# Graph kernel on one core: scatter interleaved with gather tile by tile, target one-hots all loaded from memory, half of them made by ScalarE in the unpacking

## The diff under test

All eight target one-hots of a group are stored and loaded; `remake` is gone. In the edge passes TensorE takes a tile's six gather matmuls and then a tile's three scatter matmuls of the older group, eight times, after the waits of both. In the unpacking VectorE makes the target one-hots of the first four tiles; ScalarE makes those of the last four as relu(1 - (id - k)^2), by four squares into a buffer of one group and one relu, before it copies out the preceding group. The store waits for both, and the relu waits for the store of two groups ago. GpSimd no longer keeps the target numbers for later passes.

```diff
@@ -74,8 +74,6 @@
 CW = NP // CUTS
 NQ = TILES // QUAD
 RAW = 3
-KEEP = 5
-MADE = GT - KEEP
 TURNS = -(-W // 4)
 CTS = 4
...
@@ -113,7 +111,7 @@
         keyT = dram("keyT", (ET, EP))
         blkT = dram("blkT", (ET, EP), BF16)
         ohsD = dram("ohsD", (NG, P, 2 * GT * P), U8)
-        ohdD = dram("ohdD", (NG, P, KEEP * P), BF16)
+        ohdD = dram("ohdD", (NG, P, GT * P), BF16)
         maskD = dram("maskD", (W, P, NP))
         cntD = dram("cntD", (W, P, NP), U16)
...
@@ -253,13 +251,12 @@
         ohS = carve(2, GT, 2 * P, dt=BF16)
         ohD = carve(2, GT, P, dt=BF16)
         ohsT = carve(2, 2 * GT * P, dt=U8)
-        dstl = big[:, BIG - TILES // 2:].bitcast(BF16)
+        apart = carve(QUAD, P, dt=BF16)
         dq = carve(NQ, 2)
         dqr = carve(4 * U)
         dqj = carve(NQ)
         onesf = carve(P)
         total = carve(W)
-        assert carve.at[0] <= BIG - TILES // 2
         rowjunk = ps[:, 0:NP]
 
...
@@ -658,9 +653,10 @@
                 hold(sp)
                 sp.dma_start(ohsD[bass.ds(i, 1)].rearrange("o p f -> (o p) f"), ohsT[:, r % 2, :]).then_inc(unpacked_stored[r % 2], 16)
                 sp.wait_ge(hots_ready, i * 2 + 2)
+                sp.wait_ge(ohd_made, i + 1)
                 hold(sp)
                 sp.dma_start(ohdD[bass.ds(i, 1)].rearrange("o p f -> (o p) f"),
-                             ohD[:, r % 2, 0:KEEP, :].rearrange("p a b -> p (a b)")).then_inc(dst_stored[r % 2], 16)
+                             ohD[:, r % 2, :, :].rearrange("p a b -> p (a b)")).then_inc(dst_stored[r % 2], 16)
 
             v = starts(SP, 0, *SP_SHARE)
...
@@ -697,7 +693,7 @@
                 if not s.known or s.i >= RING:
                     sp.wait_ge(scattered, base + s.lag(RING).i + 2)
                     hold(sp)
-                sp.dma_start(hot[:, s.r:s.r + 2, 0:KEEP * P], ohdD[bass.ds(s.i, 2)].rearrange("g p f -> p g f")).then_inc(hot_loaded[s.r // 2], 16)
+                sp.dma_start(hot[:, s.r:s.r + 2, :], ohdD[bass.ds(s.i, 2)].rearrange("g p f -> p g f")).then_inc(hot_loaded[s.r // 2], 16)
 
             def load_pass(base, col):
...
@@ -826,9 +822,9 @@
                 pool.wait_ge(row_pooled[r], t * SOFT + SOFT)
                 if past(i, 2):
                     pool.wait_ge(hots_ready, i * 2 - 2)
+                    pool.wait_ge(squared, i * QUAD - QUAD)
                     hold(pool)
                 span = bass.ds(i * GT, GT)
-                pool.tensor_tensor(dstl[:, span], rowst[:, r, :, 1], valid[:, span], ALU.mult)
                 for k in range(2):
                     last = pool.tensor_tensor(idm[:, r % 2, k * GT:(k + 1) * GT], rowst[:, r, :, k], valid[:, span], ALU.mult)
...
@@ -947,6 +943,22 @@
             stage_ids(QT - 1, JB - 1)
             barrier(act, "sorted")
 
+            def half_hots(t, r):
+                i = t * U + r
+                act.wait_ge(ids_masked, i + 1)
+                if past(i, 1):
+                    act.wait_ge(ohd_made, i)
+                hold(act)
+                for m in range(QUAD):
+                    at = GT + QUAD + m
+                    act.activation(apart[:, m, :], iota1b[:, 0:P], ACT.Square, scale=-1.0, bias=idm[:, r % 2, at:at + 1]).then_inc(squared, 1)
+                if past(i, 2):
+                    act.wait_ge(half_done, i * 2 - 2)
+                    act.wait_ge(dst_stored[r % 2], t * 32 + 16 * (r // 2))
+                act.wait_ge(squared, i * QUAD + QUAD)
+                hold(act)
+                act.activation(ohD[:, r % 2, QUAD:GT, :], apart[:, :, :], ACT.Relu, scale=-1.0, bias=1.0).then_inc(ohd_made, 1)
+
             def keep(t, r):
                 i = t * U + r
...
@@ -972,15 +984,20 @@
             for r in range(RING):
                 load_ids(act, v, r, *ACT_SHARE, row_loaded)
             v = starts(SCALAR, 1, *ACT_SHARE)
+            half_hots(0, 0)
             for r in range(U):
                 more_ids(0, r, v)
+                half_hots(*chunk(0, r, 1))
                 keep(0, r)
             with act.Fori(1, TRIPS - 1) as t:
                 v = starts(SCALAR, t + 1, *ACT_SHARE)
                 for r in range(U):
                     more_ids(t, r, v)
+                    half_hots(*chunk(t, r, 1))
                     keep(t, r)
             for r in range(U):
+                if r + 1 < U:
+                    half_hots(TRIPS - 1, r + 1)
                 keep(TRIPS - 1, r)
             act.wait_ge(cmat_ready, 1)
...
@@ -1246,6 +1263,8 @@
                 i = t * U + r
                 for h in range(2):
                     pe.wait_ge(hots_ready, i * 2 + (h + 1))
+                    if h:
+                        pe.wait_ge(ohd_made, i + 1)
                     if past(i, 1):
                         pe.wait_ge(ohs_kept, i * 4 + (2 * h - 2))
...
@@ -1280,35 +1299,49 @@
                 for b in range(4):
                     pe.matmul(bank(b), zerob[:, :], zerob[:, 0:1].to_broadcast([P, 512]), start=True, stop=False, skip_group_check=True)
 
-            def gather(s, base, nth):
+            def gather_ready(g, base, nth):
+                pe.wait_ge(ohs_loaded[g.r // 2], (nth * TRIPS + g.t) * 16 + 16)
+                pe.wait_ge(sliced, base + g.i + 1)
+                if not g.known or g.i >= RING:
+                    pe.wait_ge(m_ready, base + g.lag(RING).i + 1)
+                hold(pe)
+
+            def gather(g, j):
+                q = j // QUAD
+                for k in range(2):
+                    at = ((q * 2 + k) * QUAD + j % QUAD) * P
+                    for c in range(3):
+                        last = pe.matmul(pG[g.r][:, j * D:(j + 1) * D], ohsR[:, g.r, at:at + P].bitcast(F8),
+                                         slices[:, g.r, q, (3 * k + c) * D:(3 * k + c + 1) * D],
+                                         start=(k + c == 0), stop=(k + c == 3))
+                return last
+
+            def scatter_ready(g, base, nth):
+                pe.wait_ge(lo_ready, base + g.i + 1)
+                pe.wait_ge(hot_loaded[g.r // 2], (nth * TRIPS + g.t) * 16 + 16)
+
+            def scatter(g, j, w):
+                for c in range(3):
+                    last = pe.matmul(pacc[:, bass.ds(w[j], D)], hot[:, g.r, j * P:(j + 1) * P], parts[:, g.r, c, j * D:(j + 1) * D],
+                                     start=False, stop=False, skip_group_check=True)
+                return last
+
+            def turn_over(s, w, base, nth):
+
+                to, of = s.lag(S_LAG), s.lag(G_LAG)
+                if s.live(S_LAG):
+                    scatter_ready(to, base, nth)
                 if s.live(G_LAG):
-                    g = s.lag(G_LAG)
-                    pe.wait_ge(ohs_loaded[g.r // 2], (nth * TRIPS + g.t) * 16 + 16)
-                    pe.wait_ge(sliced, base + g.i + 1)
-                    if not g.known or g.i >= RING:
-                        pe.wait_ge(m_ready, base + g.lag(RING).i + 1)
-                    hold(pe)
-                    for q in range(0, GT, QUAD):
-                        for j in range(q, q + QUAD):
-                            for k in range(2):
-                                at = ((q // QUAD * 2 + k) * QUAD + j - q) * P
-                                for c in range(3):
-                                    last = pe.matmul(pG[g.r][:, j * D:(j + 1) * D], ohsR[:, g.r, at:at + P].bitcast(F8),
-                                                     slices[:, g.r, q // QUAD, (3 * k + c) * D:(3 * k + c + 1) * D],
-                                                     start=(k + c == 0), stop=(k + c == 3))
-                    last.then_inc(gathered, 1)
-
-            def scatter(s, w, base, nth):
+                    gather_ready(of, base, nth)
+                for j in range(GT):
+                    if s.live(G_LAG):
+                        got = gather(of, j)
+                    if s.live(S_LAG):
+                        put = scatter(to, j, w)
+                if s.live(G_LAG):
+                    got.then_inc(gathered, 1)
                 if s.live(S_LAG):
-                    g = s.lag(S_LAG)
-                    pe.wait_ge(lo_ready, base + g.i + 1)
-                    pe.wait_ge(hot_made, base + g.i + 1)
-                    pe.wait_ge(hot_loaded[g.r // 2], (nth * TRIPS + g.t) * 16 + 16)
-                    for j in range(GT):
-                        for c in range(3):
-                            last = pe.matmul(pacc[:, bass.ds(w[j], D)], hot[:, g.r, j * P:(j + 1) * P], parts[:, g.r, c, j * D:(j + 1) * D],
-                                             start=False, stop=False, skip_group_check=True)
-                    last.then_inc(scattered, 1)
+                    put.then_inc(scattered, 1)
 
             with pe.Fori(0, LAYERS) as l:
...
@@ -1354,8 +1386,7 @@
                 def body(s):
                     if s.r % 2 == 0:
                         two[:] = blocks(PE, s.i)
-                    scatter(s, two[s.r % 2], base, nth)
-                    gather(s, base, nth)
```

(23 more changed lines are left out.)

## The program it belongs to

```python
# first layer, five rounds
h = leaky(x @ W1[l] + b1[l]) @ W2[l] + b2[l]
e = leaky(edge_attr @ We1[l] + be1[l]) @ We2[l] + be2[l]
msg = h[src] * e * dot_scale[l]
agg = jax.ops.segment_sum(msg, dst, num_segments=n)
out = x + agg * res_w[l]
x = layernorm(out) * ln_g[l] + ln_b[l]
# second layer: deg_out**-0.5 and deg_in**-0.5 around segment_sum(h[src], dst)
# third layer: two rounds of two-headed attention over the edges (q[dst], k[src], v[src])
# last layer
msgs = relu(node_inputs[src] + edge_inputs)
agg = jax.ops.segment_sum(msgs, dst, num_segments=3125)
# after every layer: x = layernorm(x + layer(x))
```

## The kernel as it stood

| what | value |
|---|---|
| time, median of 3 runs | 7844.31 us (7841.6 to 7846.52) |
| the profiled execution, its own time | 7817.12 us |
| its span | 7815.2 us |
| busy share of TensorE matmul, weight load | 80%, 64% |
| busy share of VectorE, ScalarE, GpSimd | 68%, 38%, 35% |
| mean DMA rate over the span | 140 GB/s |

### Profiler output for the unedited kernel

How to read it: one execution, slowest core, us unless ns; L and a number is a source line. 1 busy time by engine, 2 the same in 40 slices (tenths; PEclk the granted TensorE clock), 3 DMA queues, 4 the chain that set the end, 5 groups by cost and what they waited for, 6 DMA issues and landing times. The chain is left out here.

```text
span 7815.2 us, 276543 instructions
## 1 busy us (share of the span) xinstructions
PE 6285.5 (80%) x87510; PEld 5013.5 (64%) x87511; DVE 5308.1 (68%) x15345; ACT 2933.7 (38%) x5054; POOL 2771.1 (35%) x4280
## 2 busy tenths in 40 slices
PE   4888888846666588788788788788789998999887
PEld 3666666634444377677677677677776776777676
DVE  7555554579999777677677677677865554555677
ACT  2444444424444433333333333233653332333333
POOL 2666666643333144344344344344000000000343
PEclk9888888865555699899899899799768998999999
DMA  2666666622222577577577577577441111111576
GB/s 78 172 180 181 182 179 177 182 72 73 71 73 71 187 191 191 140 193 196 138 196 193 139 193 196 133 194 192 158 178 51 68 60 44 68 60 60 138 202 174
DMA packets 1403296, 1098.82 MB, mean 141 GB/s; under 512 B 1012406, under 2 KB 1171821, under 8 KB 1393467
## 3 DMA queue, kind: packets, MB, share of 16 engines
q1 hardware_dynamic: 887994, 797.65, 33.3%
q0 software_dynamic: 224768, 240.90, 12.7%
q10 hardware_dynamic: 290304, 57.05, 4.0%
HBM read 815.28 MB, written 278.78 MB: 140 GB/s over the span
## 5 line engine op out<-in xcount | busy, mean ns | idle before, releaser
L544 POOL DMA_DIRECT2D big<-rows x2592 | 1415.2, 546 | 3721.9 <-issue 2284.6
L1309 PE MATMUL ps<-big 128*128 128x64 bf16 x20736 | 1292.7, 198 | 377.7 <-issue 356.3
L1296 PE MATMUL ps<-big 128*128 128x64 bf16 x41472 | 1418.2, 196 | 100.2 <-DVE big L1783 57.5
L1296 PEld LDWEIGHTS ps<-big 128*128 128x128 fp8e4 x41472 | 1338.4, 100 | 175.4 <-issue 135.5
L1309 PEld LDWEIGHTS ps<-big 128*128 128x128 bf16 x20736 | 985.7, 99 | 643.9 <-issue 431.1
L814 POOL DMA_INDIRECT rows<-big x800 | 1022.9, 1279 | 606.3 <-issue 360.9
L1018 ACT CAST big<-big 128x512 bf16<-128x512 f32 x720 | 445.1, 618 | 1293.4 <-DVE big L1796 1230.4
L1796 DVE TENSOR_TENSOR big<-ps,big 128x512 f32<-128x512 f32 x720 | 497.8, 691 | 608.3 <-PE ps L1296 594.1
L1255 PE MATMUL ps<-identb,big 128*128 128x128 bf16 x2304 | 472.6, 308 | 359.9 <-DVE big L1684 353.6
L1573 DVE SCALAR_TENSOR_TENSOR big<-big 128x1000 f32<-128x1000 f32 (+1 forms) x300 | 359.5, 1198 | 579.1 <-ACT big L905 435.5
L1212 PEld LDWEIGHTS ps<-big 128*125 128x125 f32 (+1 forms) x4800 | 682.6, 212 | 101.5 <-issue 57.6
(11 more groups left out here) (263 smaller groups left out, 9350.4 us busy)
## 6 DMA issues: line engine op xcount, KB each, us to landing
big<-ohsD SPq DMA_DIRECT2D x432, 512.0 KB, 3.7
big<-ohdD SPq DMA_DIRECT2D x432, 320.0 KB, 4.1
big<-rows POOLq DMA_DIRECT2D x2592, 32.0 KB, 3.6
big<-rows SPq DMA_DIRECT2D x2592, 32.0 KB, 3.5
big<-maskD SPq DMA_DIRECT2D x50, 1600.0 KB, 6.7
big<-rows ACTq DMA_DIRECT2D x1728, 32.0 KB, 3.3
big<-keyT SPq DMA_DIRECT2D x100, 488.3 KB
maskD<-big SPq DMA_DIRECT2D x25, 1600.0 KB, 6.2
```

Of the source, the lines that this page charges most:

```text
L544: eng.dma_start(edge[:, s.r, j, :], rows[bass.ds(v[s.r * (hi - lo) + j - lo], P), col]).then_inc(landed[s.r], 16)
L1296: last = pe.matmul(pG[g.r][:, j * D:(j + 1) * D], ohsR[:, g.r, at:at + P].bitcast(F8), slices[:, g.r, q // QUAD, (3 * k + c) * D:(3 * k + ...
L1309: last = pe.matmul(pacc[:, bass.ds(w[j], D)], hot[:, g.r, j * P:(j + 1) * P], parts[:, g.r, c, j * D:(j + 1) * D], start=False, stop=False ...
```

## A guess before measuring

TensorE alone was to bound the edge passes after the change, and a loop through ScalarE and the store the unpacking: 7844 - 104 + 47 = 7787 us. Predicted was 7785 us, 8 times in 10 between 7620 and 7900 us.

## Measured

Run time went down by 3.6%.

| | before | after |
|---|---|---|
| time, median of 4 runs | 7845.42 us (7841.6 to 7849.61) | 7564.06 us (7556.68 to 7571.6) |
| span of the profiled execution | 7815.2 us | 7561.9 us |
| an edge pass, mean of a group in six passes | 3.49 us | 3.11 us |
| the unpacking, mean of a group | 5.98 us | 6.38 us |

The ratio is 0.9641, 95% interval [0.9625, 0.9658]: 281 us less. The last two rows are worked out from the trace, from the starts of the same VectorE instruction in every group (the subtraction that makes the third part of a message; the addition to the counts). The six passes visit 144 groups each: 864 visits at 0.374 us less are 323 us less. In the unpacking 144 groups at 0.404 us more are 58 us more: from its first addition to the counts to its last it took 861 us before and 919 after. The difference of the two spans is 253 us.

A forecast was written before the change was run, and what follows sets the result against it.

The forecast's parts named there:

- The step that failed: Edge passes: mixing slow scatter with fast gather matmuls hides a little of TensorE's issue time, by estimate 0.06 us a group.
- The far case: Edge passes: mixing hides half of the scatter's excess instead of a little, and the time nears 7650 us.
- the removed waits: Edge passes: TensorE's waits for VectorE go away with the compare, worth 3.2/56 = 0.06 us a group.
- larger loads land in time: Edge passes: loads of target one-hots grow from 320 to 512 KB for two groups and still land in time.
- The relief of VectorE: Edge passes: VectorE loses a 0.55 us compare in each of 864 group visits, saving waits worth 0.06 us a group.
- nearly full: Edge passes: TensorE and VectorE were both taken to be nearly full before the change.
- TensorE alone bound the pass: Edge passes: with the 0.55 us compare taken from VectorE, only TensorE limits the pass.
- The loop in the unpacking: Unpacking: ScalarE's copies, store, landing and relu close a cycle of 5.8 to 6.6 us, taken as 6.3; 47 us more.

## Looking back

### Why the prediction had the direction but a fifth of the gain

It forecast 57 us less (104 in the passes, given back in part by 47 in the unpacking); measured were 281 us less, below the range of 7620 to 7900 us.

**The main cause: TensorE's register work for the scatter's offsets went behind the gather.** A scatter matmul adds at an offset held in a register, and TensorE runs twelve register instructions for a group's 24 scatter matmuls. With all 24 in a row, three matmuls of a tile started within 66 ns and the next tile's came 151 to 213 ns after the first of them: a step took 1.48 us of scatter and 1.56 us of gather. Taken in turns with six gather matmuls, nine matmuls take 0.26 to 0.27 us, 29 ns each, and the step is 2.1 us. With this order alone, and everything else as before, the kernel took 7460.43 us, a ratio of 0.9501 [0.9476, 0.9526], and a group 3.01 us instead of 3.49: 864 x 0.475 = 410 us. With a fixed offset in the old order 24 scatter matmuls took 0.87 us instead of 1.49, so neither the 16-bit weights nor adding into one place made them slow; nor did the clock, granted in full (1.00) where the gaps were seen.

**The step that failed was the size of this term.** The prediction noted that a scatter matmul took 62 ns and a gather matmul 34 ns at equal width, and gave no reason; it put 0.06 us a group on hiding a little of it by the mixing, an estimate that no row supports, where the order alone gained 0.475. The excess went away with the register instructions, so it was theirs. All of it was hidden: 24 x (62 - 29) ns are 0.79 us of TensorE's step, of which a group gained 0.475 before other limits held it.

The far case, that half of the excess is hidden, was also added up wrongly. Half of 24 x (62 - 34) ns is 0.34 us a group, 290 us over 864 visits; with the other terms kept (52 us for the removed waits, 47 for the unpacking) that makes 7549 us, where the prediction has 7650, and lies outside its own range. That 7549 is near the measured 7564.06 is chance: the order gained more, and the larger loads took part of it back.

**That larger loads land in time was wrong.** All eight target one-hots make 768 KB a group instead of 672. In the middle of a pass the DMA engines were then busy for 0.93 of the time at 247 GB/s (before: 0.71 at 191), and TensorE waited in part for the target one-hots, VectorE for edge rows. With only five of eight loaded and the rest of the change kept, a group took 2.97 us instead of 3.11: the bytes cost 864 x 0.14 = 122 us.

**The relief of VectorE was small, as said, but a little smaller still.** Taking the 0.55 us compare from VectorE was credited with 0.06 us a group. With fast scatter and equal bytes a group took 3.01 us with the compare and 2.97 without it; with the slow scatter and all loads it took 3.51 us without the compare, against 3.49 before. VectorE was not nearly full, as the prediction has it: the busy times of its rows add to 3.03 us a group, but instructions overlap at their ends, and its merged busy time was only 226 of 300 us. Nor did TensorE alone bound the pass after the change: its step took 2.1 us of a group's 3.11.

**The loop in the unpacking was right for three groups in four; that its cost came out near was partly luck.** Said was a cycle of ScalarE's four copies, the store that they release, its landing, and the relu that waits for the landing: 6.3 us a group and 47 us more. Measured were 6.38 us and 58 us more, and VectorE, with four compares fewer, was no longer the limit (busy for 333 of 400 us instead of 375). With VectorE making all target one-hots and the same large store a group took 6.02 us, so ScalarE's part and not the bytes made the stage longer. In three groups of four the relu waited about 2 us for the store, and the cycle was 6.14 us: 2.31 of copies, 1.0 to 1.15 to the issue of the store, 2.2 from there to the relu that waits for it, 0.54 to the next copies. In the fourth the relu hardly waited (0.09 us), and the group took 7.25 us: ScalarE's turn of its own loop, its issues of row loads and the four squares stood in the chain, a term that the prediction put at nothing. The store's cycle alone, in every group, would have cost 144 x (6.14 - 5.98), about 23 us, by estimate.

**The sum.** 410 us gained by the order, 35 by the compare, 122 lost to the bytes, leave 323 us less in the passes. These three add up by construction, being differences of one chain of kernels, each from one profile; two profiles with the same passes were 0.003 us a group apart. With 58 more in the unpacking it is 265 us less, beside 253 us between the two profiled spans. The part of the change beside the order costs time: the order alone had a ratio of 0.9501 [0.9476, 0.9526], the whole 0.9641 [0.9625, 0.9658], and the rest alone 1.0141 [1.0112, 1.0171].

The Trainium skill, page "Perfetto Trace Analysis", section "Optimization Strategy", says that where the most contended engine changes over time, interleaving the stretches may improve performance. Here, on a smaller scale, both stretches were TensorE's: the gather's matmuls followed one another at about 30 ns, the scatter's waited for register instructions, and one filled the gaps of the other. In the Trainium skill, the same page, section "Identifying the Most-Contended Engine", calls the matmul busy share a poor measure of how near TensorE is to its peak. The trace agrees: in the middle of a pass the matmuls were busy for 256.41 of 300 us before, yet the kernel after did more of them, 6792 instead of 6032, in 221.50 us.

### What to carry to other kernels

When two groups of the same instruction with the same shape run at different rates, find the reason before pricing a change of their order: if the slow one waits for its engine's register instructions, alternating it with instructions at fixed addresses can hide the whole difference. An engine's durations may overlap, so take how full it is from its merged busy time in a stretch. Before handing work to an engine that writes a buffer, follow who frees that buffer: if a store stands between, and that store waits for the same engine, the loop's length is the new limit. Count in it also what that engine does at the turn of its own program loop.

### What the runs showed of the hardware

Register instructions for an operand's offset can cost as much as the matmuls that they serve: a tile of three scatter matmuls took about 181 ns from start to start (213 and 151 in turn) with the offset in a register, and 89 ns with a fixed one. The sorting stage was untouched by any of these kernels, yet the first count addition of the unpacking behind it stood at 1,721 us before, 1,724 after, and 1,755 to 1,787 in the other five profiles, so differences of some 40 us between single profiles are better read within a stage.
